# Indirect transfers of the routed rows issued in three places of the pipelined step instead of five

### What does this kernel compute?

```python
x = x + linear_attention(layernorm(x))       # 16 heads of 8, RoPE, phi = elu+1, causal scan, Wo
x = x + cross_attention(layernorm(x), ctx)   # softmax over 64 keys, 16 heads of 8
x = x + moe(layernorm(x))                    # below
# moe: xn = layernorm(xf) * ln_scale + ln_bias ; probs = softmax(xn @ gate_w.T)
#   the best 2 of 8 experts, probabilities normalised to their sum + 1e-5
#   out = swiglu(xf, shared) + sum_e w[:, e:e+1] * swiglu(xf, expert e)     (hidden 128, inter 256)
```

### What was edited?

A transfer is now addressed by its number k = 0..7 and not by tile. Transfer 0 is issued after `a_values(a, 2)` of the same step. Transfers 1 to 4 wait for `b_values(b-1, 2)` of the next step, TensorE's first work there, and 5 to 7 for `b_values(b-1, 3)`. POOL's other work is put in another order around them. TensorE's, ACT's and DVE's programs are not touched. The last step sends all eight together, as before.

```diff
-            def c_scatter(d, par, t):
+            def c_scatter(d, par, k):
-                if t == 0:
+                if k == 0:
...
-                for n in range(TOP):
-                    pool.indirect_dma_start(routed[:, :], ...
+                t, n = divmod(k, TOP)
+                pool.indirect_dma_start(routed[:, :], ...
...
+            def values_of_a(a, j):
+                if a in range(GROUPS):
+                    pool.wait_ge(S["a_av"], NP * a + j + 1)
+            def values_of_b(b, j):
+                if b in range(GROUPS):
+                    pool.wait_ge(S["b_av"], NP * b + j + 1)
...
             def step(s, par):
...
-                if on(d - 1) and (not s_is_last(s - 1)):
-                    c_scatter(d - 1, odd, 2)
+                sent = on(d - 1) and not s_is_last(s - 1)
+                if sent:
+                    values_of_b(b - 1, 2)
+                    for k in range(1, 5):
+                        c_scatter(d - 1, odd, k)
+                if on(a):
+                    a_block(a, 2, par)
                 if on(e) and (not s_before(s, -1)):
                     rsqrt(e, a_mv, ...)
-                if on(a):
-                    a_block(a, 2, par)
...
-                if on(d - 1) and (not s_is_last(s - 1)):
-                    c_scatter(d - 1, odd, 3)
+                if sent:
+                    values_of_b(b - 1, 3)
+                    for k in range(5, GT * TOP):
+                        c_scatter(d - 1, odd, k)
+                if on(f):
+                    a_rope(f)
+                if on(c):
+                    rsqrt(c, c_mv, ...)
                 if on(b):
                     b_block(b, 3, par)
...
-                if on(h):
-                    b_block(h, 0, odd)
-                if on(f):
-                    a_rope(f)
-                if on(h):
-                    b_block(h, 1, odd)
-                if on(c):
-                    rsqrt(c, c_mv, ...)
                 if on(a):
                     a_block(a, 3, par)
                 if on(h):
+                    b_block(h, 0, odd)
+                    b_block(h, 1, odd)
                     b_block(h, 2, odd)
...
                 if on(h):
                     rsqrt(h, b_mv, ...)
-                if not s_is_last(s) and on(d):
-                    c_scatter(d, par, 0)
...
+                if not s_is_last(s) and on(d):
+                    values_of_a(a, 2)
+                    c_scatter(d, par, 0)
                 if on(f):
                     a_block(f, 1, odd)
-                if not s_is_last(s) and on(d):
-                    c_scatter(d, par, 1)
```

More of the change, by code:

```diff
@@ L1249, in c_scatter @@
                     carry_wait(1).then_inc(S["c_tick"], 1)
-                for n in range(TOP):
-                    pool.indirect_dma_start(routed[:, :], bass.IndirectOffsetOnAxis(ap=c_idx[:, par, t, n:n + 1], axis=0),
-                                            c_row[:, par, t, n, :], None, bounds_check=ROWS - 1, oob_is_err=False)\
-                        .then_inc(c_sc[par], 16)
+                t, n = divmod(k, TOP)
+                pool.indirect_dma_start(routed[:, :], bass.IndirectOffsetOnAxis(ap=c_idx[:, par, t, n:n + 1], axis=0),
+                                        c_row[:, par, t, n, :], None, bounds_check=ROWS - 1, oob_is_err=False)\
+                    .then_inc(c_sc[par], 16)
             def split_shared_weights():
@@ L1284, in step @@
                         split_weights(n)
-                if on(d - 1) and (not s_is_last(s - 1)):
-                    c_scatter(d - 1, odd, 3)
+                if sent:
[5 more added lines that the diff above has]
+                if on(c):
+                    rsqrt(c, c_mv, c_rs, c_nm, S['c_ag'], S['c_pw'], S['c_rsd'], S['c_xf'])
                 if on(b):
@@ L1290, in step @@
                     c_destination(d, par)
-                    for t in range(GT):
-                        c_scatter(d, par, t)
-                if on(h):
-                    b_block(h, 0, odd)
-                if on(f):
-                    a_rope(f)
-                if on(h):
-                    b_block(h, 1, odd)
-                if on(c):
-                    rsqrt(c, c_mv, c_rs, c_nm, S['c_ag'], S['c_pw'], S['c_rsd'], S['c_xf'])
+                    for k in range(GT * TOP):
+                        c_scatter(d, par, k)
                 if on(a):
```

### What did one profiled run look like?

The page is one execution under the profiler, slowest core; times in us unless marked ns, Lnnn a source line. Parts: engine busy times, 40 slices in busy tenths (PEclk is TensorE's granted clock), DMA queues, the critical chain, the costliest instruction groups (busy, mean ns, idle before and its releaser), DMA issues.

```text
span 879.5 us, 37321 instructions
## 1 busy us (share of the span) xinstructions
PE 756.5 (86%) x14611; PEld 593.4 (67%) x14611; DVE 651.3 (74%) x1704; ACT 588.3 (67%) x1185; POOL 558.9 (64%) x761
## 2 busy tenths in 40 slices
PE   3688988988988997999898887996999999999990
PEld 2465666666666665766665555885889999998670
DVE  1246787898889888998878897687567777778663
ACT  2467888788878887987777676442266666666550
POOL 5355445878877787798666776358046666665651
PEclk9699999999999999999999998997999999999995
DMA  8301111022202102221220204202113333346656
GB/s 240 91 20 45 41 51 51 29 72 64 63 31 70 57 29 69 64 62 36 66 60 29 76 17 119 70 16 71 50 49 87 91 89 92 84 113 197 201 173 181
DMA packets 96040, 68.55 MB, mean 78 GB/s; under 512 B 9681, under 2 KB 88028, under 8 KB 95873
## 3 DMA queue, kind: packets, MB, share of 16 engines
q1 hardware_dynamic: 84592, 47.95, 20.4%
q0 software_dynamic: 8640, 16.93, 5.8%
q10 hardware_dynamic: 2640, 1.31, 0.5%
HBM read 43.05 MB, written 24.02 MB: 76 GB/s over the span
## 4 chain that ended last, share of the span: by engine, by line
PE 60%; DVE 15%; issue 9%; ACT 7%; SPq 4%; POOL 2%; DMA 1%; POOLq 0%; ACTq 0%; DVEq 0%
PE pair_x L855 10%; PE bank L873 6%; PE pair_x L568 6%; PE pair_x L659 5%; PE bank L676 4%; PE bank L485 4%; ACT Am L958 3%; PE bank L605 3%; PE bank L747 2%; PE pair_x L735 2%; PE pair_y L735 2%; PE bank L505 2%; DVE mx L1443 2%; PE pair_x L543 2%; DVE Ex L1447 2%
## 5 line engine op out<-in xcount | busy, mean ns | idle before, releaser
L1346 POOL DMA_INDIRECT mixed<-f_y,f_x x142 | 139.6, 983 | 107.1 <-issue 62.4
L1251 POOL DMA_INDIRECT routed<-c_row,c_idx x128 | 132.1, 1032 | 41.6 <-issue 41.4
L1136 ACT ACTIVATE qk<-pair_x 128x256 f32<-128x256 f32 x142 | 54.5, 384 | 63.5 <-PE pair_x L855 63.5
L958 ACT ACTIVATE Am<-pair_x 128x1024 f32<-128x1024 f32 x64 | 65.2, 1019 | 46.4 <-PE pair_x L568 46.4
L873 PEld LDWEIGHTS bank<-Qblk,Am 128*128 128x128 f32 x568 | 83.6, 190 | 17.2 <-issue 6.7
L1200 POOL TENSOR_TENSOR Kblk<-ctxT,con 128x512 f32<-128x512 f32 x64 | 66.2, 1045 | 44.3 <-PE pair_y L568 35.8
L568 PE MATMUL pair_x<-Qblk,KQ 32*64 32x256 f32 x1024 | 89.2, 411 | 3.1 <-issue 3.0
L873 PE MATMUL bank<-Qblk,Am 128*128 x568 | 87.6, 277 | 1.6 <-issue 0.8
L568 PE MATMUL pair_y<-Kblk,KQ 32*64 32x256 f32 x1024 | 87.4, 410 | 0.2 <-issue 0.2
L1447 DVE TENSOR_TENSOR Ex<-pair_y,mx 128x1024 f32<-128x1024 f32 x64 | 78.4, 1225 | 2.2
L993 ACT COPY ExT<-pair_x 128x1024 f32<-128x1024 f32 x64 | 64.5, 1009 | 22.6 <-PE pair_x L659 22.0
(11 more groups left out here) (203 smaller groups left out, 2040.3 us busy)
## 6 DMA issues: line engine op xcount, KB each, us to landing
f_x<-routed SPq DMA_DIRECT2D x142, 65.0 KB, 1.9
ctxD<-in_ctx SPq DMA_DIRECT2D x32, 256.0 KB
ctxP<-in_ctx SPq DMA_DIRECT2D x16, 256.0 KB
maskB<-in_mask_BxS_if SPq DMA_DIRECT2D x16, 256.0 KB
Cblk<-mixed SPq DMA_DIRECT2D x16, 256.0 KB
Kblk<-mixed SPq DMA_DIRECT2D x16, 256.0 KB
block_out<-X SPq DMA_DIRECT2D x11, 256.0 KB
mixed<-f_y,f_x POOLq DMA_INDIRECT x142, 2.3
```

The source lines that it names most:

```text
L958: act.activation(Am[:, j % 2].rearrange("p i s r n -> p (i s r n)"), pair_x[:, :], ACT.Relu)\
L1251: pool.indirect_dma_start(routed[:, :], bass.IndirectOffsetOnAxis(ap=c_idx[:, par, t, n:n + 1], axis=0), c_row[:, par, t, n, :], None, bou ...
L1346: pool.indirect_dma_start(mixed[:, :], bass.IndirectOffsetOnAxis(ap=f_x[:, u, D + 1:D + 2].bitcast(I32), axis=0), f_y[:, u, :], None, boun ...
```

### What were the times without the change?

| what | value |
|---|---|
| median of 3 runs (lowest to highest) | 875.33 us (874.89 to 877.78) |
| the profiled execution's own time, and its span | 881.34 us, 879.5 us |
| busy: TensorE matmul, weight load | 756.5 us (86%), 593.4 us (67%) |
| busy: DVE, ACT, POOL | 651.3 us (74%), 588.3 us (67%), 558.9 us (64%) |
| chain that ended last | PE 60%, DVE 15%, issue 9%, ACT 7%, SP queue 4%, POOL 2% |
| the group's indirect transfers on POOL (line 1251) | 128 of them, 132.1 us busy, 1032 ns mean, 41.6 us idle before |

### Faster or slower?

The kernel now needs 2.9% more time.

The changed kernel takes 902.82 us (median of 10 runs, 895.9 to 906.13) against 876.93 us of the kernel before in the same sessions (median of 10, 874.03 to 879.74). The ratio is 1.0291, with a 95% interval of 1.0258 to 1.0323: some 26 us slower. The forecast was 867 us.

A forecast was written before the change was run, and what follows sets the result against it. The prediction took TensorE, with a DVE stretch in the step's middle, to set the pace. About 13 us saved from holes, less 4 to 5 us for the late inverse root, gave about 8 us less: 867 us, range 857 to 879.

The forecast's parts named there:

- The pace of a step is set by TensorE and a DVE stretch in its middle.: Where the change acts, TensorE and a DVE stretch in the step's middle set the pace of about 30 us.
- The holes in TensorE's value products are made by the transfers.: Before value products, transfers delay TensorE's instructions; its empty time on "issue" there was 10.8 and 8.3 us.
- Two thirds of 19.1 us, 13 us, are saved.: Moving seven of eight transfers off value products saves two thirds of TensorE's 19.1 us empty there, about 13 us.
- The inverse root ends 0.7 us too late, which costs 4 to 5 us.: POOL's third-norm root ends 3.4 us later, 2.7 spare; ACT's queue shifts 0.7 us in some ten steps, costing 4 to 5.
- It could end slower, at 885 us: Slower case, chance 0.22: holes move with transfers; POOL delays ACT 0.7 us and score operands 1 us in ten steps.

### Why was the prediction wrong?

The forecast was 867 us, 8 us less; measured were 902.8 us against 876.9. The main cause of the loss, about 16 of 26 us: in POOL's new order the two RoPE multiplications fall on DVE's choice of the second expert, whose products take two operands from SBUF and stand still while POOL reads SBUF. A product of 0.19 us took up to 2.76 us; TensorE, which waits for the end of that DVE chain, waited 27.3 us for it in place of 8.9. The second cause, about 9 us, is the inverse root of the third norm, which comes too late on POOL.

| kernel | us | over the kernel before |
|---|---|---|
| the change | 902.8 | 2.91% |
| the change, RoPE's multiplications on POOL replaced by fills of the same length | 887.4 | 1.12% |
| the same, and the inverse root ahead of the fills | 876.0 | 0.13% (nothing measurable) |
| the change, the inverse root ahead of the RoPE multiplications | 880.3 | 0.55% |
| the change, RoPE's part ahead of transfers 5 to 7 | 901.8 | 2.73% |
| the change without the three added waits | 924.6 | 5.32% |
| the kernel before, RoPE's part two places later on POOL | 895.4 | 2.06% |

Point by point:

- *The pace of a step is set by TensorE and a DVE stretch in its middle.* Right, and the more important half was the DVE stretch. It was not asked what POOL's moved work does to it; no term of the sum stood for that. This is the step that failed: the missing term is about 16 us, the part of the loss (1.79 of 2.91 points) that went when fills stood in for RoPE's multiplications. The kernel before shows the price at another dose: with RoPE's part alone moved two places later, and the transfers where they were, it became 18 us slower. Part of the price shows as TensorE's clock: of eight waits of 2.7 to 3.1 us for DVE, five were followed by about 3 us at a granted clock of 0.50 to 0.54, where the kernel before has 1.00 at the same place of every step; TensorE was busy 5 us longer for the same matmuls.
- *The holes in TensorE's value products are made by the transfers.* This is the other step that failed. TensorE's empty time on "issue" before them was 10.8 + 8.3 us and is 10.0 + 8.7 us. The hole of 1.72 us stands between the 92nd and 93rd matmul of the same pair of products in both traces, in the second with no transfer issued within 10 us before it. A transfer at 338.02 us in a hole that began at 337.38 was a coincidence of two things that recur each step. The first transfer of the kernel before came at 152.25 us, and a hole of 1.99 us stood ahead of matmuls at 123.27 us: the trace of before held the answer. What the holes do keep step with is the loading of instructions. The trace has packets of 16 KB on a queue of the kind "instruction" (q8, 121 of them): one from 336.41 to 337.67 us in the kernel before, one from 350.34 to 351.59 in the one after, and the 1.72 us hole ends 1.43 and 1.46 us behind them. All 21 holes in value products of the kernel before, and all 20 of the kernel after, end 1.2 to 1.6 us behind the end of such a packet. So the prediction was probably right that TensorE lacked instructions there, and wrong about what kept them; that is read from two traces, and no run changed it.
- *Two thirds of 19.1 us, 13 us, are saved.* Measured: 0.4 us less on those rows. Once both causes of loss are out, RoPE's reads left out among them, the kernel with held transfers stands at 876.0 us against 875.6: holding them brought nothing that can be measured. The sum of the holes varies even where no transfer is moved: with RoPE's part alone moved two places later in the kernel before it is 8.5 + 5.2 = 13.7 us, and that kernel was slower.
- *The inverse root ends 0.7 us too late, which costs 4 to 5 us.* The mechanism was right and the size too small. ACT waited for it 20.0 us in 11 steps, 1.8 us each, and bringing the root 2 us forward gave back about 9 us (1.12% to 0.13%). With the fills in place, where DVE no longer hides it, TensorE waited 8.1 us for the copy behind the third norm and 3.3 us for the norm itself.
- *It could end slower, at 885 us, if the holes move with the transfers and POOL holds up ACT by 0.7 us and the operands of the scores by 1 us a step.* Of this only the late ACT happened. The holes stayed where they were, and in the kernel after TensorE's list of waits has none for an operand of the scores that POOL builds. That the kernel took 887.4 us with the held DVE products removed, near this 885, is luck: the sum was made of other terms.

The misses add up: 13 us that were not there to be saved, 16 us that had no term, and 4 to 5 us by which the late root was too cheap make 33 to 34 us, the distance from 8 us faster to 26 us slower.

The two causes do not simply add. With RoPE's part moved ahead of transfers 5 to 7, TensorE's wait for DVE fell to 8.4 us, and still nothing was won: the three transfers came later, ACT's third norm waited 22.3 us for them to land, as it writes over their source buffer, and TensorE waited 14.4 us for that norm. Whichever of DVE's positions and ACT's norm is later sets when TensorE goes on. The added waits are not what costs: without them the same order took 924.6 us, since POOL's block products then ran in a row over the same DVE chain, and with them, once both causes are out, the kernel is level with the one before.

The Trainium skill has this contention on its page "SBUF — State Buffer", section "Who interferes with whom": a DVE instruction with two SBUF inputs contends with a GpSimd instruction that reads SBUF, and not with one that only writes it. The traces agree on both halves: 2.67 us for a product that began 0.57 us ahead of the multiplications, 0.19 us for one as far ahead of the fills, and 0.19 us for the next sum beside the fills.

What stays open: why instructions reach TensorE late at those fixed places of its program, and what makes up the 0.4 points between the two kernels with the root first, with and without RoPE's reads. Their intervals overlap; one wait of TensorE for DVE at about 150 us, in the last step before the first transfers, took 3.6 us with the reads, and no wait for DVE at this place took more than 0.6 us without them.

### What carries over to other kernels?

Before moving an instruction on POOL, list what DVE runs at its new time: DVE work with two SBUF operands is held by a POOL instruction that reads SBUF, DVE work that reads PSUM or has one operand is not (a reduction of PSUM took 1.19 us beside the RoPE multiplications where these ran ahead of transfers 5 to 7, and 1.21 on average in the kernel before). The busy shares show nothing of it: DVE's is 74% in both kernels. In a trace the sign is an instruction whose longest duration is many times its shortest and that ends together with one of another engine. And before a hole is put down to something that runs beside it, look for the same hole at the same instruction where that something is absent.

### What did the runs show of the hardware?

- A DVE product held by POOL can wait for two POOL instructions, not one: 2.67 us, through the end of a transfer's issue and both RoPE multiplications (2.05 us together). Why it is already held in the 0.57 us before the first multiplication's recorded start is not shown. In the kernel before with RoPE's part later, three products in a row waited for one POOL instruction each (0.70, 0.97 and 0.74 us).
- A POOL instruction of 4 columns that raises to a power takes 1.04 us, and small DVE products beside it still took 0.19 us (at 307.31 us in the run without the added waits): this short read did not hold DVE for the length of the instruction that the profile shows.
- An indirect transfer on POOL did not hold DVE's product either: in the changed kernel one took 0.19 us at 307.44 us, with the transfer from 307.24 to 308.21, and with the fills behind the same transfer the next one took 0.19 us too.
- TensorE's granted clock was low after long waits: after waits of 2.7 to 3.1 us, five of eight in the kernel after were followed by about 3 us at 0.50 to 0.54; after the waits of 0.6 to 1.3 us at the same place in the kernel before it stayed at 1.00.
- TensorE's holes in runs of small matmuls end 1.2 to 1.6 us behind a 16 KB instruction packet, 41 of 41 in the two traces.
